# Attention scores of 32 queries: only the diagonal blocks, in small tiles of the array, and a value bias as a row of the matmul

**Profiler page.** How to read it: one execution, slowest core, us unless ns; L and a number is a source line. 1 busy time by engine, 2 the same in 40 slices (tenths; PEclk the granted TensorE clock), 3 DMA queues, 4 the chain that set the end, 5 groups by cost and what they waited for, 6 DMA issues and landing times. The chain is left out here.

```text
span 2363.3 us, 38836 instructions
## 1 busy us (share of the span) xinstructions
PE 2014.4 (85%) x13812; PEld 1739.2 (74%) x13812; DVE 1131.6 (48%) x2087; ACT 889.9 (38%) x1447; POOL 943.8 (40%) x673
## 2 busy tenths in 40 slices
PE   5895989854999994799999999867756999999993
PEld 4543767644999993688888888755546999999993
DVE  4135282746655557233333333467843544554442
ACT  2111131321666662233333333332323555555551
POOL 2000332102777775332333323143204666666653
PEclk9897899985999997799999999889877999999997
DMA  3393101013888886311011010010015666666653
GB/s 129 127 339 131 41 1 54 1 37 120 269 282 280 273 280 228 108 37 37 27 36 36 27 36 27 10 45 23 0 37 187 215 206 212 213 206 207 217 195 118
DMA packets 102292, 298.50 MB, mean 126 GB/s; under 512 B 10912, under 2 KB 27936, under 8 KB 102208
## 3 DMA queue, kind: packets, MB, share of 16 engines
q1 hardware_dynamic: 76768, 232.36, 29.3%
q0 software_dynamic: 11840, 38.81, 5.2%
q10 hardware_dynamic: 13600, 26.22, 3.0%
HBM read 264.84 MB, written 32.51 MB: 126 GB/s over the span
## 5 line engine op out<-in xcount | busy, mean ns | idle before, releaser
L133 PE MATMUL banks<-ra 128*128 128x256 f32 (+3 forms) x3004 | 979.3, 326 | 63.5 <-DVE x L1039 24.4
L134 PE MATMUL banks<-ra 128*128 128x256 f32 (+3 forms) x3004 | 964.0, 321 | 0.0
L135 PE MATMUL banks<-ra 128*128 128x256 f32 (+3 forms) x3004 | 962.1, 320 | 0.0
L133 PEld LDWEIGHTS banks<-ra 128*128 128x128 f32 (+1 forms) x3004 | 577.0, 192 | 126.2 <-issue 41.4
L135 PEld LDWEIGHTS banks<-ra 128*128 128x128 f32 (+1 forms) x3004 | 575.9, 192 | 43.0
L134 PEld LDWEIGHTS banks<-ra 128*128 128x128 f32 (+1 forms) x3004 | 577.7, 192 | 35.3
L1474 POOL TENSOR_TENSOR ra<-fa,ra 128x1024 fp32r<-128x1024 f32 x187 | 446.7, 2389 | 236.6 <-ACT ra L1507 235.6
L1507 ACT ACTIVATE ra<-fa 128x1536 fp32r<-128x1536 f32 x190 | 281.5, 1483 | 85.5 <-DMA fa<-in_L_units 68.3
L1591 DVE TENSOR_TENSOR ra<-fa,ra 128x256 fp32r<-128x256 f32 x190 | 162.1, 853 | 92.0 <-ACT ra L1531 92.0
L331 POOL TENSOR_TENSOR ra<-fa,ra 128x2048 fp32r<-128x2048 f32 (+2 forms) x22 | 85.5, 3897 | 280.9 <-ACT ra L325 274.3
L1566 DVE TENSOR_TENSOR ra<-fa,ra 128x512 fp32r<-128x512 f32 x190 | 133.6, 703 | 115.8 <-ACT ra L1507 109.1
(11 more groups left out here) (222 smaller groups left out, 2369.2 us busy)
## 6 DMA issues: line engine op xcount, KB each, us to landing
fa<-in_L_units SPq DMA_DIRECT2D x190, 768.0 KB, 4.6
fa<-in_ctxT SPq DMA_DIRECT2D x64, 514.0 KB, 4.9
ea_y_scratch<-fa ACTq DMA_DIRECT2D x35, 512.0 KB, 4.6
fa<-in_ctx SPq DMA_DIRECT2D x32, 512.0 KB, 5.4
eb_y_scratch<-fa ACTq DMA_DIRECT2D x15, 512.0 KB, 4.0
fa<-in_L_attn_w_qkvT SPq DMA_DIRECT2D x6, 1024.0 KB, 7.3
normed_scratch<-na SPq DMA_DIRECT2D x16, 256.0 KB, 2.1
x<-in_x SPq DMA_DIRECT2D x1, 2048.0 KB, 8.4
```

The source lines that it names most:

```text
L133: pe.matmul(psum, lh, rh, start=first, stop=False)
L134: pe.matmul(psum, lh, rl, start=False, stop=False)
L135: return pe.matmul(psum, ll, rh, start=False, stop=last)
```

**Old kernel.**

| what | value |
|---|---|
| median of 3 runs | 2368.79 us |
| the profiled execution: its own time | 2365.08 us |
| its span | 2363.3 us |
| TensorE busy, matmuls | 2014.4 us (85%) |
| VectorE busy | 1131.6 us (48%) |
| ScalarE busy | 889.9 us (38%) |
| GpSimd busy | 943.8 us (40%) |
| first self attention, steps of the two halves | 289 to 366 us and 410 to 480 us |
| second self attention, steps of the two halves | 1568 to 1634 us and 1650 to 1718 us |
| VectorE busy in these four stretches | 57.12, 53.50, 54.49, 54.29 us |
| TensorE busy in these four stretches | 64.85, 59.97, 48.36, 47.13 us |
| granted TensorE clock in them | 0.93, 0.93, 0.86, 0.82 |

**Computes.**

```python
def _L0_attn_ref(x, ln_gamma, ln_beta, w_qkv, w_out, b_out):
    ...
        q, k, v = (reshape(q) * scale, reshape(k), reshape(v))
        sim = jnp.einsum('bhid,bhjd->bhij', q, k)
        mask_value = -jnp.finfo(sim.dtype).max
        causal = jnp.triu(jnp.ones((n, n), dtype=bool), k=1)
        sim = jnp.where(causal, mask_value, sim)
        sim = sim - jax.lax.stop_gradient(jnp.max(sim, axis=-1, keepdims=True))
        attn = jax.nn.softmax(sim, axis=-1)
        out = jnp.einsum('bhij,bhjd->bhid', attn, v)
        ...
        return jnp.einsum('bne,de->bnd', out, w_out) + b_out

def _L1_attn_ref(z, wq, wk, wv, fcq_w, fcq_b, fck_w, fck_b, fcv_w, fcv_b, fco_w, fco_b):
    ...
    q = z @ wq @ fcq_w + fcq_b
    k = z @ wk @ fck_w + fck_b
    v = z @ wv @ fcv_w + fcv_b
    ...
    scores = jnp.einsum('bihd,bjhd->bhij', q, k) / scale
    attn = jax.nn.softmax(scores, axis=-1)
    out = jnp.einsum('bhij,bjhd->bihd', attn, v)
    out = out.reshape(b, n, N_HEAD * D_V)
    return out @ fco_w + fco_b
```

**Modification.** Scores: for each pair of heads and each sequence two matmuls (one for each head, from partitions 0 to 63 and 64 to 127) write a 32x32 block straight to the partitions of that sequence, so that the wanted blocks of 8 heads lie side by side in PSUM. The four gathering copies go; in the second attention maximum and subtraction read PSUM, in the first one predicated copy on 128 partitions stays. In the second attention the value matmul has a 65th row: the data are one there (zero in the low part), the weights are the bias, and the bias add on GpSimd goes. The rows are filled on VectorE ahead of the loops.

```diff
@@ second attention, before the halves (vector engine)
+                    wide = ones[DH:P, 0:1].bitcast(F32).to_broadcast([P - DH, T])
+                    dve.tensor_copy(rv[0][DH:P, :], wide)
+                    dve.tensor_scalar(rv[1][DH:P, :], wide, -1.0, None, ALU.add)
@@ half_of_heads (gpsimd)
-                    def v_bias(n, u):
-                        if low_rank:
-                            eng.wait_ge(s_vk, n + 1)
-                            v = vg[u].rearrange("p c t -> p (c t)")
-                            pool.tensor_tensor(v, v, bvb[:, heads], ALU.add).then_inc(s_vg, 1)
...
@@ shifted (vector)
-                        bs = banks[:, 4 * u + 1:4 * u + 3, :].rearrange("p k (h t) -> p (k h) t", h=4)
+                        bs = banks[:, 4 * u + 1:4 * u + 3, 0:EC * NQ].rearrange("p k (h t) -> p k h t", h=EC)
...
-                        for j in range(SEQ):
-                            rows = slice(NQ * j, NQ * j + NQ)
-                            if low_rank:
-                                ins = dve.tensor_copy(ss[u][rows], bs[rows, :, rows])
-                            else:
-                                ins = dve.copy_predicated(ss[u][rows], mask[rows].bitcast(U32), bs[rows, :, rows])
-                        links.link(ins)
-                        links.link(dve.reduce_max(mx[:, u, :], ss[u], AX_X))
-                        dve.tensor_tensor(sh[u], ss[u], mx[:, u, :].unsqueeze(2).to_broadcast([P, HH, NQ]),
+                        tops = mx[:, u, :].rearrange("p (k h) -> p k h", k=2)
+                        if low_rank:
+                            source = bs
+                        else:
+                            source = by_bank(ss[u])
+                            links.link(dve.copy_predicated(source, by_bank(mask).bitcast(U32), bs))
+                        links.link(dve.reduce_max(tops, source, AX_X))
+                        dve.tensor_tensor(by_bank(sh[u]), source, tops.unsqueeze(3).to_broadcast([P, 2, EC, NQ]),
                                           ALU.subtract).then_inc(s_sh, 1)
@@ scores (tensor)
-                        for h in range(HH):
-                            rows = slice(DH * (h % 2), DH * (h % 2) + DH)
-
-                            ins = pe.matmul(banks[:, 4 * u + 1 + h % 2, (h // 2) * P:(h // 2 + 1) * P],
-                                            qg[u][rows, h // 2, :], kg[u][rows, h // 2, :], start=True, stop=True)
+                        eng.sem_inc(s_began, 1)
+                        for c in range(EC):
+                            for j in range(SEQ):
+                                own = slice(NQ * j, NQ * j + NQ)
+                                for k in range(2):
+                                    rows = slice(DH * k, DH * k + DH)
+
+                                    ins = pe.matmul(banks[own, 4 * u + 1 + k, c * NQ:(c + 1) * NQ],
+                                                    qg[u][rows, c, own], kg[u][rows, c, own], start=True, stop=True)
                         ins.then_inc(s_s, 1)
@@ values (tensor)
-                            ins = mm3(banks[:, 4 * u, :], xg[u][0][0:DH], xg[u][1][0:DH], wv[0][0:DH], wv[1][0:DH])
+                            ins = mm3(banks[:, 4 * u, :], xg[u][0][0:DH + 1], xg[u][1][0:DH + 1], wv[0][0:DH + 1], wv[1][0:DH + 1])
@@ layouts
-        "L1_attn_fcvv": np.concatenate([i["L1_attn_fcv_w"], i["L1_attn_fcv_w"]]),
+        "L1_attn_fcv": np.concatenate([i["L1_attn_fcv_w"], i["L1_attn_fcv_b"][None], np.zeros((DH - 1, 2 * HH * DH), np.float32)]),
```

More of the change, by code:

```diff
@@ L686, in self_attention @@
             mask, ss = f.take(HH, NQ), [f.take(HH, NQ) for _ in range(2)]
-            bqc, bkc, bvb = f.take(2 * EC), f.take(2 * EC), f.take(2 * HD)
+            bqc, bkc = f.take(2 * EC), f.take(2 * EC)
             f1 = f.at
@@ L713, in constant_loads @@
                     loads += [(bqc, d["L1_attn_fcq_b"]),
-                              (bkc, d["L1_attn_fck_b"]),
-                              (bvb, d["L1_attn_fcv_b"].partition_broadcast(P))]
+                              (bkc, d["L1_attn_fck_b"])]
                 for dst, src in loads:
@@ L750, in _ @@
                         eng.wait_ge(s_mm, j + 1)
-                        act.activation((rqk, rv)[k][0][:, h * HALF:(h + 1) * HALF], banks[:, j, :],
+                        own = slice(0, DH if k else P)
+                        act.activation((rqk, rv)[k][0][own, h * HALF:(h + 1) * HALF], banks[own, j, :],
                                        ACT.Copy).then_inc(s_hi, 1)
@@ L759, in _ @@
                         eng.wait_ge(s_hi, j + 1)
-                        tok = slice(h * HALF, (h + 1) * HALF)
-                        dve.tensor_tensor((rqk, rv)[k][1][:, tok], banks[:, j, :],
-                                          (rqk, rv)[k][0][:, tok].bitcast(F32), ALU.subtract)
+                        tok, own = slice(h * HALF, (h + 1) * HALF), slice(0, DH if k else P)
+                        dve.tensor_tensor((rqk, rv)[k][1][own, tok], banks[own, j, :],
+                                          (rqk, rv)[k][0][own, tok].bitcast(F32), ALU.subtract)
+                    wide = ones[DH:P, 0:1].bitcast(F32).to_broadcast([P - DH, T])
+                    dve.tensor_copy(rv[0][DH:P, :], wide)
+                    dve.tensor_scalar(rv[1][DH:P, :], wide, -1.0, None, ALU.add)
                 @block.tensor
@@ L775, in self_attention @@
             for hh, (buffers, programs) in enumerate((first_half, second_half)):
-                half_of_heads(tag, low_rank, hh, scale, HD, EC, bo, pb, mask, ss, bqc, bkc, bvb, rqk, rv, buffers,
+                half_of_heads(tag, low_rank, hh, scale, HD, EC, bo, pb, mask, ss, bqc, bkc, rqk, rv, buffers,
                               programs, second_half[1] if hh == 0 else None, constant_loads, constants)
@@ L795, in half_weights @@
                 wqk = (r.take(HD), r.take(HD))
-                weights = [(*wqk, d["L1_attn_fcqk"][:, heads]), (*wv, d["L1_attn_fcvv"][:, heads]),
+                weights = [(*wqk, d["L1_attn_fcqk"][:, heads]), (*wv, d["L1_attn_fcv"][:, heads]),
                            (*wo, d["L1_attn_fco_w"][heads, :].rearrange("(c p) n -> p c n", p=P))]
@@ L815, in half_weights, with half_of_heads @@
             return (qt, kt, f2, r2, w), programs
-        def half_of_heads(tag, low_rank, hh, scale, HD, EC, bo, pb, mask, ss, bqc, bkc, bvb, rqk, rv, buffers, programs,
+        def half_of_heads(tag, low_rank, hh, scale, HD, EC, bo, pb, mask, ss, bqc, bkc, rqk, rv, buffers, programs,
                           following, constant_loads, constants):
@@ L895, in half_of_heads @@
                                              "o_high", "o_low", "out", "x_added", "links"))
-            s_passed, s_qk, s_vk, s_xb = (sem(f"{name}_{n}") for n in ("passed", "qk_tile", "v_unbiased", "x_biased"))
+            s_passed, s_qk, s_xb, s_began = (sem(f"{name}_{n}") for n in ("passed", "qk_tile", "x_biased", "scores_began"))
             src = rv if low_rank else (xh, xl)
-            if not low_rank:
-                s_vk = s_vg
             def all_steps(engine, step, before=lambda i: None, after=lambda: None):
@@ L935, in x_tile @@
                             pool.tensor_tensor(x[:, n, :], x[:, n, :], bo, ALU.add).then_inc(s_xb, 1)
-                    def v_bias(n, u):
-                        if low_rank:
-                            eng.wait_ge(s_vk, n + 1)
-                            v = vg[u].rearrange("p c t -> p (c t)")
-                            pool.tensor_tensor(v, v, bvb[:, heads], ALU.add).then_inc(s_vg, 1)
                     x_tile(0, 0)
                     x_tile(1, 1)
-                    v_bias(0, 0)
                     if hh == 0:
@@ L950, in _ @@
                             x_tile(2 * i + u + 2, u)
-                            v_bias(2 * i + u + 1, 1 - u)
-                    v_bias(NT - 1, 1)
                 @block.scalar
@@ L969, in keep_v @@
                         eng.wait_ge(s_o, n + 1)
-                        act.activation(vg[u], chunks(banks[:, 4 * u, :]), ACT.Copy).then_inc(s_vk, 1)
+                        act.activation(vg[u], chunks(banks[:, 4 * u, :]), ACT.Copy).then_inc(s_vg, 1)
                     def o_high(n, u):
@@ L1000, in shifted, with by_bank @@
                     def shifted(n, u):
-                        bs = banks[:, 4 * u + 1:4 * u + 3, :].rearrange("p k (h t) -> p (k h) t", h=4)
+                        bs = banks[:, 4 * u + 1:4 * u + 3, 0:EC * NQ].rearrange("p k (h t) -> p k h t", h=EC)
+                        def by_bank(ap):
+                            return ap.rearrange("p (k h) t -> p k h t", k=2)
                         eng.wait_ge(s_s, n + 1 + LEAD)
                         eng.sem_inc(s_passed, 1)
-                        for j in range(SEQ):
-                            rows = slice(NQ * j, NQ * j + NQ)
-                            if low_rank:
-                                ins = dve.tensor_copy(ss[u][rows], bs[rows, :, rows])
-                            else:
```

(10 more changed lines are left out.)

**Predicted.** VectorE was taken to carry the second attention's loop, TensorE nearly the limit once the copies go. Terms: 21 + 9 + 8 - 2 = 36 us, less 2 for longer scores; forecast 2335 us, range 2322 to 2354.

**Effect.** Run time went down by 1.6%.

The kernel after takes 2334.94 us (median of 4 runs, 2332.42 to 2337.43) against 2371.2 us for the kernel before beside it (4 runs): a ratio of 0.9843, 95% interval 0.9819 to 0.9868, or some 36 us faster. The profiled execution has a span of 2332.8 us, 30.5 us less than the one before. That one was a quick one of its kernel (2365.08 us against the median of 2371.2), so the two traces lie closer together than the medians.

The account below looks back on a forecast made before the run.

Parts of the forecast that it names:

- Steady steps of the second attention: Second attention's loop: without the four copies a step loses about 1.5 us, over some 14 steady steps 21 us.
- each reading of PSUM: Second attention: maximum and subtraction now read PSUM, at perhaps 0.05 us more each.
- Starts: Second attention, start of each half: copies and GpSimd's bias add ahead of TensorE go, about 4.5 us a half, 9 us.
- First attention: Four masked copies become one, 1.3 us a tile; 3 us for second half's steady steps, 5 us for two starts.
- Scores: TensorE's 64 small pairs take 1.0 to 1.5 us against 1.16 for 16 wide ones; 2 us subtracted for longer scores.
- the fills: Two fills of the value matmul's 65th row cost about 2 us.
- The way to slower: Small pair at 72 ns: scores take 4.6 us, both loops become TensorE's, kernel near 2415 us; chance of slower 0.05.

**Why the prediction was right, and where steps of it missed.**

The time (2335 us forecast, 2334.94 us measured) was met partly by luck, because misses cancelled. In the profiled executions the starts and steps of the two attentions gave 46.1 us where 38 were forecast; and some 12 us, which the forecast did not have, went to a lower clock in products whose code is the same.

**Main cause.** The second attention's loop was VectorE's, and four copies of 32 partitions for each tile lay on its chain. With them gone a step of the second half took 6.46 us in place of 8.22. Putting the copies alone back brought the step to 8.21 us and the kernel to 2374.0 us, where the kernel before took 2369.2; in the profiled executions it took back 36.8 of the 46.1 us that the starts and steps had gained. The new scores without the bias row took 2331.5 us; the bias row without the new scores took 2369.8 us, the kernel before's time.

**Steady steps of the second attention.** Forecast 21 us, measured 23.6 us in the profiled executions (12.19 and 11.40). The forecast charged 0.05 us for each reading of PSUM; the maximum took 417 ns from PSUM and 420 ns from SBUF. In the first half the step fell by 1.94 us, more than the copies' 1.71, because without the copies less of VectorE's work falls beside GpSimd's adds. VectorE (DVE) and GpSimd (POOL) in one such step of the kernel before:

```profile
1608.78 1.30 POOL L941 TENSOR_TENSOR fa<-fa 128x512 f32<-128x512 f32 x1 [4.61 <-ACT fa L970]
...
1609.26 0.42 DVE L1014 TENSOR_REDUCE fa<-fa 128x8 f32<-128x256 f32 x1
...
1609.71 0.65 DVE L1015 TENSOR_TENSOR fa<-fa 128x256 f32<-128x256 f32 x1
...
1610.71 1.29 POOL L935 TENSOR_TENSOR x<-x,fa 128x512 f32 x1
...
1611.54 0.74 DVE L1028 TENSOR_TENSOR fa<-fa 128x256 f32<-128x256 f32 x1
```

The subtraction (line 1015) and the multiply (line 1028) each take 0.42 us with no add beside them. After the change they took 0.42 to 0.43 and 0.60 us there, and the wait for the exponentials rose by 0.18 us. That is not owed to the loss of the bias add: with the new scores and the bias add kept, the step was 5.91 us too, against 5.89. The Trainium skill's GPSIMD Engine Reference, section "Key points", says that GpSimd shares its SBUF interfaces with VectorE and contends with VectorE's instructions that have two SBUF inputs. The traces agree: in the first attention of the kernel before, a VectorE multiply of 0.42 us took 1.23 us beside a GpSimd add of 1.29 us, while the maximum above, which has one input, kept its 0.42 us beside such an add.

**Starts.** Forecast 9 us for the second attention, measured 11.8 (5.78 and 6.05). The bias add gave 1.3 us a start and the copies 3.2 to 3.5. The term that was left out is the scores themselves, 1.2 us a start: those of the first tile, which stand ahead of everything else, took 2.07 us before and 0.88 after, at a granted clock of 0.50.

**First attention.** Forecast 8 us, measured 10.7, of which the two starts are 5.5 where 5 were forecast. In the first half the steps took 60.69 us after 60.68: the loop runs through the value product, ScalarE's copy of it and the exponentials, as forecast, and the saved copies became waiting. The second half gave 5.2 us where 3 were forecast. Only 2.6 of them are the steady steps that the forecast meant; the other 2.5 came in the first step, which TensorE fills: it ran at a granted clock of 1.00 in place of 0.76. In the three traces with the copies that step ran at 0.69 to 0.76, in the three without them at 1.00; why the clock went with them was not tried.

**Scores.** This step failed in its sign. The prediction took 1.0 to 1.5 us for 64 small pairs and subtracted 2 us in the sum. Going round eight tiles of the array in turn, they took 0.76 us against 1.16 for the 16 wide ones, 12 ns a pair, so nothing was to be subtracted. On the starts they were even a gain, as said above.

**What the sum lacked.** The starts and steps gave 46.1 us in the profiled executions, and the span fell by 30.5. Of the difference 12.3 us lie in stretches that hold q and k products with unchanged code: 13.38 us became 20.88, and 21.45 became 26.26, as the granted clock fell from 1.00 to 0.53 and from 0.88 to 0.56. The 48 matmuls of each kept TensorE busy 8.0 and 6.8 us longer, of which 7.50 and 4.81 us show in the stretches; the rest of the second was slack, a wait for ScalarE at their end that fell from 4.48 to 2.53 us. 1.3 us more are the fills, which lengthened the gap ahead of those products from 1.66 to 2.96 us (2 us were forecast). The last 2 us are what remains of gains and losses elsewhere. In the medians, 36 us apart, less is lost than in this pair, as the profiled execution of the kernel before was a quick one. That the clock fell is shown; that the change makes it fall is not. In the first of these products it fell as well with the bias row but the old scores (20.1 us at 0.55) and with the new scores but no bias row (19.7 us at 0.56), and it held in the whole change with the two fills moved to the front of VectorE's block (13.5 us at 0.99). All runs of the kernel before follow the clock in the same way, from 2360.1 us at a mean of 0.923 to 2377.6 us at 0.916.

**The way to slower.** That a small pair might cost 72 ns, as a wide one does, did not happen; the later 32x32 tiles, 32 pairs in 0.72 us, were the better guide.

**What to carry to other kernels.**

A predicated copy on 32 partitions cost as much here as one on 128 with the same elements per partition (440 and 438 ns), so four gathering copies are four full prices: lay the result out where it is produced, and let the reader take it from PSUM. Before pricing a removed instruction, ask which chain sets each loop: the same saving was worth 1.8 us a step in one loop and nothing in another that ran through a different engine. Where stretches follow that are mostly TensorE's, look at the granted clock in them before comparing two executions: the stretch with the same 48 matmuls took 13.4 or 20.8 us here. And read a change from its own stretches as well as from the total: with the copies put back, the total was the kernel before's, while the starts and steps were still 9.3 us shorter.

**What the runs showed of the hardware that was not expected.**

- 64 weight loads and 64 matmuls of 64x32 weights and 32 columns, going round eight tiles of the array, took 0.76 us at the full clock and 0.88 us at 0.50 of it in the starts, where the 16 wide pairs had taken 1.16 us and, at 0.50, 2.08 us: the lower clock cost the small ones a sixth, the wide ones four fifths.
- In the scores of the second tile, at the start of the first attention's second half, the last 2 of 64 matmuls came late, with no wait that the profile shows. The line of the kernel after:

```profile
415.88 0.26 PE L1067 MATMUL banks<-fa 64*32 64x32 f32 x2 [1.81 <-issue]
```

  The three other kernels with small score tiles show it at the same place, with 1.43 to 1.86 us; the traces with wide scores do not. Those four programs move 1.02 MB of instructions over their queue, the two with wide scores 0.87 MB. The cause was not tried.
- With the copies put back, TensorE's granted clock over the second attention's loops and products was 0.74 (1560 to 1738 us), with nearly the same step lengths as in the kernel before, which had 0.85 (1553 to 1728 us).
